# The first unit of an interaction tower on one core: layers 0 and 1 by column halves, threads 18 slots apart, first loads reordered

### Which function is being tuned?

```python
x0 = embeddings                      # (B, 32, 16)
xk = x0
outs = []
for W in (W0, W1, W2):               # (32, 32, 64), (32, 64, 64), (32, 64, 64)
    xk = jax.nn.relu(jnp.einsum('bmd,bhd,mhk->bkd', x0, xk, W))
    outs.append(jnp.sum(xk, axis=2))
z = jnp.concatenate(outs, axis=1)
h = jnp.concatenate([z, dense_ctx], axis=1)
h = jnp.maximum(h @ W_top1 + b_top1, 0.0)
h = jnp.maximum(h @ W_top2 + b_top2, 0.0)
y = h @ W_top3
```

### What does the change do?

1. **Column halves.** For unit (0,0) alone, layers 0 and 1 split each matmul by columns: the first 256 into partitions 0 to 63 of `acc[0]`, the other 256 into partitions 64 to 127 of `acc[1]`, with the same weights loaded into either half of PE. ACT empties the two parts one after the other.
2. **The plan around it.** Layer 1 of (0,0) is planned 0.66 slots per step, its layer 2 starts at slot 14 (with a gap of 5 slots after its tenth step), thread 1 runs 18 slots behind.
3. **Loads.** The first loads of the two threads are interleaved block by block. PE's first matmuls no longer wait for `w1` and `w2`; the first step of layer 1 does.
4. **Gathers.** POOL's gathers for j = 2 come after its first product, not ahead of it.
5. Layer 0 of (1,1) waits until ACT has read layer 1 of (0,0) out of `acc[1]`.

```diff
-DELTA = 16
+DELTA = 18
...
+SPLIT_BEGIN, SPLIT_PACE, SPLIT_L2 = DELTA - 15.5, 0.66, DELTA - 4
...
+def split(c, j, layer):
+    return (c, j) == (0, 0) and layer < 2
...
     if j < 0:
-        return begin(c, 0) - 6
+        return (-6, SPLIT_BEGIN + 4)[c]
...
     if j < 0:
-        return begin(c, 0) - L0_STEPS
+        return (-L0_STEPS, SPLIT_L2 - 1.1)[c]
...
+def step_slot(c, j, layer, i):
+    at = begin(c, j)
+    if split(c, j, layer):
+        return at + SPLIT_BEGIN + SPLIT_PACE * i
+    if (c, j, layer) == (0, 0, 2):
+        return at + SPLIT_L2 + i + (L0_STEPS if i >= 10 else 0)
+    return at + (layer - 1) * L2_SLOT + i
...
         if j + AHEAD < UNITS:
-            works += [(at - 3 + 3.7 * e, "gather", c, j + AHEAD, 0, e) for e in range(GATHERS)]
+            first, pace = ((SPLIT_L2 + 2, 1.6), (SPLIT_L2 + 14, 1.9))[c] if j == 0 else (at - 3, 3.7)
+            works += [(first + pace * e, "gather", c, j + AHEAD, 0, e) for e in range(GATHERS)]
...
+        def made_in(c, j, layer):
+
+            if split(c, j, layer):
+                first, second = slice(0, COLS // 2), slice(COLS // 2, COLS)
+                return [(first, acc[0][out_half(0), first]), (second, acc[1][out_half(1), second])]
+            return [(slice(0, COLS), acc[j % 2][out_half(c), :])]
...
-            sp.dma_start(w_sb[0][:], w1).then_inc(weights, 16)
-            sp.dma_start(w_sb[1][:], w2).then_inc(weights, 16)
+            sp.dma_start(w_sb[0][:], w1).then_inc(step_weights, 16)
+            sp.dma_start(w_sb[1][:], w2).then_inc(step_weights, 16)
...
                     for half in range(2):
-                        nc.scalar.activation(x_ps[out_half(half), BANK[layer + 1, c], :], a[out_half(c), :],
-                                             ACT.Relu).then_inc(x_ps_made[layer + 1][c], 1)
+                        for cols, part in made_in(c, j, layer):
+                            done = nc.scalar.activation(x_ps[out_half(half), BANK[layer + 1, c], cols], part, ACT.Relu)
+                        done.then_inc(x_ps_made[layer + 1][c], 1)
...
+            def accumulate(c, j, layer, w, x, first, last):
+                for cols, part in made_in(c, j, layer):
+                    done = nc.tensor.matmul(part, w, x[:, cols], start=first, stop=last)
+                return done
...
+                    if (c, j) == (1, 1):
+                        pe.wait_ge(out_made[1][0], 1)
...
+                if (c, j, layer, i) == (0, 0, 1, 0):
+                    pe.wait_ge(step_weights, 32)
...
-            pe.wait_ge(weights, 16 * 6)
+            pe.wait_ge(weights, 16 * 4)
```

More of the change, by code:

```diff
@@ L162, in pe_order @@
         if j >= 0:
-            works += [(at + i, "step", c, j, 1, i) for i in range(STEPS)]
-            works += [(at + L2_SLOT + i, "step", c, j, 2, i) for i in range(STEPS)]
+            works += [(step_slot(c, j, layer, i), "step", c, j, layer, i) for layer in (1, 2) for i in range(STEPS)]
         if j + 1 < UNITS:
@@ L182, in act_order @@
         if j >= 0:
-            works.append((at + STEPS, "finish", 1, c, j))
+            works.append((SPLIT_L2 - 1.1 if (c, j) == (0, 0) else at + STEPS, "finish", 1, c, j))
             works.append((at + UNIT_SLOTS, "finish", 2, c, j))
@@ L196, in dve_order @@
         at = begin(c, j)
-        works += [(at + i - LEAD, "product", c, j, 1, i, width) for i, width in dve_groups(c, j, 1)]
-        works += [(max(at + L2_SLOT + i - LEAD, at + STEPS + 2.5 + i / 100), "product", c, j, 2, i, width)
+        works += [(step_slot(c, j, 1, i) - LEAD, "product", c, j, 1, i, width) for i, width in dve_groups(c, j, 1)]
+        earliest = SPLIT_L2 - 2 if (c, j) == (0, 0) else at + STEPS + 2.5
+        works += [(max(step_slot(c, j, 2, i) - LEAD, earliest + i / 100), "product", c, j, 2, i, width)
                   for i, width in dve_groups(c, j, 2)]
@@ L417, in _ @@
             sp.dma_start(in_pair_sb[:], in_pair).then_inc(weights, 16)
[L418 to L426 removed]
+            sp.dma_start(w_sb[0][:], w1).then_inc(step_weights, 16)
+            sp.dma_start(w_sb[1][:], w2).then_inc(step_weights, 16)
+            stage(0, 0)
+            sp.wait_ge(x0_staged[0], 32)
+            load_first_step(0, 0)
+            load_block(0, 0, 0)
+            load_block(0, 0, 1)
+            stage(1, 0)
+            load_block(0, 0, 2)
+            sp.wait_ge(x0_staged[1], 32)
+            load_first_step(1, 0)
+            load_block(0, 0, 3)
+            load_block(1, 0, 0)
+            load_block(1, 0, 1)
+            stage(0, 1)
+            load_block(1, 0, 2)
+            sp.wait_ge(x0_staged[0], 64)
+            load_first_step(0, 1)
+            load_block(1, 0, 3)
+            load_block(0, 1, 0)
+            load_block(0, 1, 1)
+            stage(1, 1)
+            sp.wait_ge(x0_staged[1], 64)
+            load_first_step(1, 1)
+            load_block(1, 1, 0)
+            load_block(1, 1, 1)
             for work, c, j, blk in in_order_of_sp:
@@ L508, in finish @@
             def finish(layer, c, j):
-                a, h, tile = acc[j % 2], j % 2, j // 2
+                h, tile = j % 2, j // 2
                 wait_layer(act, layer, c, j)
@@ L625, in sums @@
                                      start=True, stop=True).then_inc(sums_made, 1)
+            def accumulate(c, j, layer, w, x, first, last):
+                for cols, part in made_in(c, j, layer):
+                    done = nc.tensor.matmul(part, w, x[:, cols], start=first, stop=last)
+                return done
             def layer0(c, j, i):
-                a = acc[j % 2][out_half(c), :]
                 if i == 0:
@@ L649, in step @@
                         pe.wait_ge(pool_made[c], pool_before(c, j, layer, i) + 1)
-                    done = nc.tensor.matmul(a, w, pool_ring[:, c, i % 2, :], start=first, stop=last)
+                    done = accumulate(c, j, layer, w, pool_ring[:, c, i % 2, :], first, last)
                     if i % 2:
@@ L657, in step @@
                         pe.wait_ge(dve_made[c], n + width)
-                    done = nc.tensor.matmul(a, w, dve_ring[:, c, n % DVE_RING + i - at, :], start=first, stop=last)
+                    done = accumulate(c, j, layer, w, dve_ring[:, c, n % DVE_RING + i - at, :], first, last)
                     if i == at + width - 1:
```

32 lines of the change are left out of this document (13 added, 19 removed).

### What did one profiled run look like?

One profiled execution on the slowest core, in us unless ns is written; L12 is line 12 of the kernel. 1 busy time (PEld: TensorE's weight loads), 2 busy tenths in 40 slices (PEclk: granted clock), 3 DMA queues, 4 the chain that ended last, 5 costly groups with the idle time before them and its releaser, 6 DMA issues.

```text
span 629.0 us, 8379 instructions
## 1 busy us (share of the span) xinstructions
PE 606.1 (96%) x2884; PEld 210.1 (33%) x2884; DVE 514.3 (82%) x454; ACT 322.1 (51%) x539; POOL 444.0 (71%) x346
## 2 busy tenths in 40 slices
PE   2788999999999999999999999999999999999998
PEld 1522333333333333333333333333333333333354
DVE  0058499999989998999999998999899998888600
ACT  1225546564636465564556463646546455643554
POOL 6777577878787878788787878787887876456400
PEclk9998999999999999999999999999999999999999
DMA  4886877877776768777678777677776767750000
GB/s 128 288 286 219 285 253 259 284 254 281 268 264 215 281 235 266 262 247 259 235 280 282 277 245 256 221 278 266 254 258 248 263 246 279 268 160 35 1 0 1
DMA packets 45199, 144.49 MB, mean 230 GB/s; under 512 B 9619, under 2 KB 24085, under 8 KB 32870
## 3 DMA queue, kind: packets, MB, share of 16 engines
q1 hardware_dynamic: 36966, 141.85, 62.3%
q0 software_dynamic: 8192, 2.11, 3.1%
HBM read 139.21 MB, written 4.72 MB: 229 GB/s over the span
## 4 chain that ended last, share of the span: by engine, by line
PE 95%; ACT 2%; DMA 1%; SPq 1%; DVE 1%; issue 0%; DVEq 0%
PE acc L658 68%; PE acc L650 13%; PE x_ps L624 5%; PE x_ps L691 2%; PE sums_ps L691 2%; PE acc L636 2%; DMA w_sb<-in_w 1%; PE acc L710 1%; ACT x_ps L520 1%; DVE dve_ring L579 1%; PE sums_ps L698 1%; PE acc L638 0%; ACT pair_squares L501 0%; PE sums_ps L705 0%; PE sums_ps L624 0%
## 5 line engine op out<-in xcount | busy, mean ns | idle before, releaser
L579 DVE TENSOR_TENSOR dve_ring<-x_wide,x_ps 128x1024 f32<-128x1024 f32 x428 | 488.2, 1212 | 62.1 <-issue 39.5
L658 PE MATMUL acc<-dve_ring,w_sb 128*64 128x512 f32 x1712 | 492.2, 595 | 5.8 <-DVE dve_ring L579 5.8
L460 POOL DMA_INDIRECT gathered<-in_table,idx x256 | 243.9, 953 | 69.6 <-issue 63.6
L472 POOL TENSOR_TENSOR pool_ring<-x_wide,x_sb 128x1024 f32<-128x1024 f32 x84 | 199.1, 2379 | 81.4 <-ACT x_sb L529 48.3
L658 PEld LDWEIGHTS acc<-dve_ring,w_sb 128*64 128x64 f32 x1712 | 155.1, 137 | 294.7 <-issue 273.4
L650 PE MATMUL acc<-pool_ring,w_sb 128*64 128x512 f32 x336 | 139.5, 592 | 0.0
L636 PE MATMUL acc<-pair_squares,w_sb 128*64 128x512 f32 x256 | 115.7, 592 | 2.4 <-ACT pair_squares L501 2.4
L520 ACT ACTIVATE x_ps<-acc 64x512 f32<-64x512 f32 x128 | 73.0, 570 | 77.9 <-PE acc L658 64.4
L524 ACT ACTIVATE layer_out<-acc 64x512 f32<-64x512 f32 x96 | 56.5, 588 | 60.3 <-PE acc L658 35.8
L501 ACT ACTIVATE pair_squares<-x_ps 128x1024 f32<-128x1024 f32 x32 | 32.8, 1026 | 98.3 <-PE sums_ps L624 98.3
L529 ACT COPY x_sb<-layer_out 64x512 f32<-64x512 f32 x128 | 79.0, 617 | 3.6
(11 more groups left out here) (36 smaller groups left out, 131.3 us busy)
## 6 DMA issues: line engine op xcount, KB each, us to landing
x_wide<-x_rows SPq DMA_DIRECT2D x96, 1024.0 KB, 7.8
x_wide<-x_rows SPq DMA_DIRECT2D x32, 768.0 KB, 5.6
x_wide<-x_rows SPq DMA_DIRECT2D x32, 256.0 KB
gathered<-in_table,idx POOLq DMA_INDIRECT x256, 5.4
x_rows<-gathered SPq DMA_DIRECT2D x32, 128.0 KB, 2.3
w_sb<-in_w SPq DMA_DIRECT2D x2, 512.0 KB, 5.1
x_rows<-gathered SPq DMA_DIRECT2D x32, 16.0 KB, 2.6
x_wide<-in_W_top SPq DMA_DIRECT2D x1, 512.0 KB, 6.4
```

Source lines behind the costliest of these rows:

```text
L460: pool.indirect_dma_start(gathered[:, c, j % 2, e * DIM:(e + 1) * DIM], None, table, bass.IndirectOffsetOnAxis(ap=idx[:, unit, e:e + 1], a ...
L472: nc.gpsimd.tensor_tensor(pool_ring[:, c], x0_step(c, j, layer, 2 * d, 2).rearrange("p (s n) -> p s n", n=COLS), x_sb[:, layer - 1, c, :]. ...
L579: nc.vector.tensor_tensor(dve_ring[:, c, slot:slot + width, :], x0_step(c, j, layer, i, width).rearrange("p (s n) -> p s n", n=COLS), x_ps ...
L658: done = nc.tensor.matmul(a, w, dve_ring[:, c, n % DVE_RING + i - at, :], start=first, stop=last)
```

### What were the times without the change?

| | us |
|---|---|
| runs | 632.88, 628.41, 630.33 |
| median | 630.33 |
| profiled execution, own time | 630.75 |
| its span, first to last instruction | 629.0 |
| PE busy | 606.1 |
| DVE busy | 514.3 |
| POOL busy | 444.0 |
| ACT busy | 322.1 |

### What happened to the run time?

The kernel now needs 0.99% less time.

| | before | changed kernel |
|---|---|---|
| median of the runs on one chip | 631.61 us (10 runs, 628.41 to 633.54) | 625.11 us (10 runs, 622.72 to 626.59) |
| ratio | | 0.9901, 95% interval 0.9879 to 0.9924 |
| profiled execution, span | 629.0 us | 624.0 us |

The forecast was 625.3, in a range of 622.0 to 628.8, with most of the chance on a change of less than one per cent. The time came out there, the change of less than one per cent only just. The way to it did not: two terms were wrong by 3 to 6 us each, with opposite signs. Some luck is in the level too: the forecast took 5.0 off a median of 630.33, and the kernel before, measured again, stands at 631.61, so that the gain in the table is 6.5.

A forecast was written before the change was run, and what follows sets the result against it. PE's slots were taken as the bound, the end following thread 1's first step. That step moved from a clock-corrected 53.1 to 47.1, gaining 6.0; less 1.0 given back, 5.0 off the median 630.33 gave 625.3 us, range 622.0 to 628.8.

The forecast's parts named there:

- The start: PE's first matmul at 7.8 without waiting for `w1` and `w2`, `sums` of (0,0) at 20.3; gain 2.6, at least 1.0.
- The split: Column halves in unit (0,0): 0.50 us per split step, so layer 0's five steps take 2.5 in place of 4.55.
- The rival that weight loads add to the matmuls: Split steps in (0,0) take 0.98, above the 0.86 they replace, so the split doesn't pay: 633.4 us; chance 5%.
- Emptying `acc`: After layer 0 of (0,0), four activations replace two, 1.56 us in all; DVE starts 1.65 later, at 26.8.
- Blocks 2 and 3: Loads of (0,0) behind the staging of (1,0): landing at 32.0 and 35.5, so layer 1 ends at 38.9.
- gathers as late as before: Rival: gathers of (1,0) land at 29.1, thread 1's first step comes at 49.7, gain 2.2: 628.1 us; chance 14%.
- the prediction's own sign (after 28): At the start of SP's loads: the prediction is wrong if SP stages (1,0) after 28 us.
- Given back: Losses: 0.5 us for late loads of (1,1) or (0,2), bound 2, and 0.5 for the clock, bound 1.7; 1.0 together.
- So the end is thread 1's first step plus a constant: Whole span: the end follows that step, provided PE never waits and thread 0's lead covers the small network's 16 slots.
- Everything in time: Rival: gathers land at 25, no late loads or clock loss, thread 1 steps at 45.3, gain 7.8: 622.5 us; chance 25%.
- DVE did not fall behind in the steady part: Rival denied here: PE waits for one DVE product (1.14 us) in each of 15 units, 17 us: 642; chance 6%.

The follow-up runs named there:

- the run with the start undone: The changed kernel with its first matmul again held until the two step weights `w1` and `w2` have landed; 624.55 us median, ratio 0.9890.
- the second profile: The changed kernel unaltered, profiled again in a second set of runs; 623.62 us median (4 runs), ratio 0.9902, span 621.6 us.
- the run with layer 0 at slot 24: The changed kernel with layer 0 of unit (0,1) planned at slot 24, not 26; 623.68 us median (4 runs), ratio 0.9898, span 619.7.

### Why the prediction came out right, point by point

*The start.* First matmul 7.63 (7.8), sums 20.56 (20.3), layer 0 at 22.89 (22.6): right as times, wrong as worth. The prediction let them reach the end through layer 1; the run with the start undone, in which layer 1 began 4.8 later and thread 1's first step came 1.4 later, shows that most of it is lost in the waits for blocks 2 and 3.

*The split.* Layer 0's twenty instructions took 24.72 + 0.60 - 22.89 = 2.43, 0.49 per step; 0.50 was predicted. The rival that weight loads add to the matmuls would need 0.98. The Trainium skill (TensorE: Matmul & The Clock Gate, Part 3, What overlaps and what doesn't) lets a weight load overlap only with matmuls of other row groups, while the text above that list also lets a load into the background weight buffer go ahead. This case's trace does not agree with the list: 32.62 us of weight loads ran within 100.00 us in which PE had no gap. Emptying `acc` and the first product came at 26.93 (26.8), the first step at 28.30 (28.2).

*Blocks 2 and 3.* The times are those of the rival "gathers as late as before". SP staged (1,0) at 28.05 and not 26.5, which by the prediction's own sign (after 28) is wrong; the products came at 34.10 and 38.45, where 32.0 and 35.5 were forecast for the landings, and thread 1's first step at 50.38, not 47.1 (the rival had 49.7). But late gathers are not the whole reason. In the second profile SP staged (1,0) at 26.97, near the forecast, and DVE's timeline still has

```profile
33.48 2.35 DVE L627 TENSOR_TENSOR dve_ring<-x_wide,x_ps 128x1024 f32<-128x1024 f32 x2 [1.33 <-DMA x_wide<-x_rows]
38.41 2.35 DVE L627 TENSOR_TENSOR dve_ring<-x_wide,x_ps 128x1024 f32<-128x1024 f32 x2 [2.58 <-issue]
```

There block 3 was issued at 29.60, 2.6 earlier than the 32.16 of the first profile, and landed at 38.33, against 38.37. The term that was too small is the loads' own time: from issue to landing block 2 took 5.0 and 5.5 us in the two profiles, where 4.6 was taken, and block 3 landed 4.4 and 4.95 behind it, where 3.5 was taken. Why they took that long no run shows. Nor was it load traffic that made the gathers land late in the first profile, as the prediction had it for the kernel before: from 24 to 28 us the DMA share was 0.46.

*Given back.* The late loads took 0.52 and 1.75 in the profiled execution, where 0.5 was taken for them and 2 was the bound; in the second profile they took nothing. The clock did fall behind the longer wait (0.50). That the loads hid most of it, as was said, fits DVE's waits for blocks 2 and 3, and no run shows it apart.

*The step that failed* is the sentence "So the end is thread 1's first step plus a constant", with the two slots of thread 0's lead at nothing and only the clock, 1.7, credited as a change. The constant fell by 6.3 us. From the first step to the sums of (0,2) it was 31.64 and is 24.27 without late loads; from there to the end it was 545.9 and is 546.95.

Of the 7.4 between the marks 1.7 is the clock behind 51.44. Another 1.72 is two slots that thread 1 now takes after the mark and not ahead of it. They are paid again there, so that nothing was right as their net price; the stretch after the mark grew by 1.05 alone, and what gave the other 0.7 back I did not find. The next 2.6 are the three steps of layer 0 of (0,1) that stood alone and no longer do. The prediction says that a half that works alone wastes the other half, and did not look for such slots behind thread 1's first step. The last 1.35 stand ahead of this row of the kernel before:

```profile
78.46 4.69 PE L658 MATMUL acc<-dve_ring,w_sb 128*64 128x512 f32 x20 [0.49 <-DVE dve_ring L579]
```

There thread 0's last step of layer 2 stood alone too (76.94, 0.86), and PE waited 0.49 for DVE; the changed kernel has neither. These parts add up to 7.4. That steps of layer 0 standing alone cost time is shown by the run with layer 0 at slot 24, which took 1.0 for the last one; the rest of the division is read from the order of instructions, and argued. No run has the 18 slots, or the later gathers, by themselves.

*The sum.* Forecast: 4.3 by the first step, 1.7 by the clock, 1.0 given back: 5.0. Measured in the profiles: 1.06 by the first step, 31.64 - 24.27 = 7.4 in the stretch, less 2.3 for late loads, less 1.05 after it: 5.1, against 5.0 between the spans. Two errors of the opposite sign met: that is luck. The second profile, without late loads, gives 7.4 between the spans.

*The other rivals.* "Everything in time" did not happen before 50 us. DVE did not fall behind in the steady part: PE is busy in 100.00 of 100 us.

### What carries over to other kernels?

Before adding up gains at the start, find the last mark after which two traces run alike, and ask which chains end in it; a gain on one of them counts only until the next takes over. Where two threads share an engine by halves, count the slots in which one thread has two steps: the busy figure shows 100% there too. And profile the same kernel more than once before explaining 2 us of a transfer's lateness.
